# Causal attention: maxima over up to 1024 columns from two pairs of PSUM banks, score stacks of two heads in two partition halves

**Profiler page.** One profiled execution on the slowest core, in us unless ns is written; L12 is line 12 of the kernel. 1 busy time (PEld: TensorE's weight loads), 2 busy tenths in 40 slices (PEclk: granted clock), 3 DMA queues, 4 the chain that ended last, 5 costly groups with the idle time before them and its releaser, 6 DMA issues. The chain is left out here.

```text
span 3058.6 us, 59817 instructions
## 1 busy us (share of the span) xinstructions
PE 2683.0 (88%) x17048; PEld 1981.6 (65%) x17048; DVE 1908.3 (62%) x3913; ACT 1524.8 (50%) x3397; POOL 466.0 (15%) x417
## 2 busy tenths in 40 slices
PE   6699999999999999957785677699999999999980
PEld 5555555555555555536663536588899999999970
DVE  5576666666666666636765373543357777777763
ACT  3256665666666666634443120232356777767750
POOL 0100000000000000006766254370000000000007
PEclk9789999999999999978896798599999999999995
DMA  4511111111111111010000201430126655666635
GB/s 157 157 22 23 22 22 22 22 25 27 23 22 22 22 22 22 11 54 14 14 7 6 27 0 38 163 112 14 58 90 200 204 197 190 194 199 205 195 123 153
DMA packets 147123, 237.08 MB, mean 78 GB/s; under 512 B 14184, under 2 KB 82808, under 8 KB 143760
## 3 DMA queue, kind: packets, MB, share of 16 engines
q1 hardware_dynamic: 125856, 204.27, 23.4%
q0 software_dynamic: 6144, 16.79, 1.7%
q10 hardware_dynamic: 14960, 14.42, 1.4%
HBM read 174.56 MB, written 49.81 MB: 73 GB/s over the span
## 5 line engine op out<-in xcount | busy, mean ns | idle before, releaser
L587 DVE TENSOR_REDUCE maxes<-ps_m 128x1 f32<-128x512 f32 (+3 forms) x1280 | 732.7, 601 | 384.3 <-PE ps_m L694 197.5
L651 ACT ACTIVATE probs<-ps_s 128x512 f32<-128x512 f32 (+1 forms) x1280 | 644.9, 549 | 447.3 <-PE ps_s L711 217.2
L711 PE MATMUL ps_s<-q_stack,k_stack 128*128 128x512 f32 (+1 forms) x1280 | 550.4, 434 | 4.8 <-ACT probs L651 4.6
L691 PE MATMUL ps_m<-k_stack,q_stack 96*128 96x512 f32 (+3 forms) x1280 | 513.9, 406 | 25.5 <-DMA k_stack<-q_k_hi 25.1
L711 PEld LDWEIGHTS ps_s<-q_stack,k_stack 128*128 128x128 f32 x1280 | 245.8, 192 | 295.8 <-ACT probs L651 254.6
L727 PE MATMUL ps_o<-probs,v_stack 128*32 128x512 f32 (+1 forms) x2560 | 339.2, 562 | 0.5 <-ACT probs L651 0.5
L1984 ACT ACTIVATE moe_silu<-ex_ps_g 128x256 f32<-128x256 f32 (+3 forms) x376 | 158.0, 420 | 317.9 <-PE ex_ps_u L142 188.1
L691 PEld LDWEIGHTS ps_m<-k_stack,q_stack 96*128 96x128 f32 x1280 | 253.6, 198 | 49.8 <-issue 25.3
L140 PE MATMUL ex_ps_y<-moe_dnh,moe_hh 128*128 128x256 f32 (+1 forms) x880 | 271.2, 308 | 0.0
L1934 DVE TENSOR_TENSOR moe_h<-moe_silu,ex_ps_u 128x256 f32<-128x256 f32 (+1 forms) x329 | 153.3, 466 | 157.0 <-ACT moe_silu L1984 153.6
L141 PE MATMUL ex_ps_y<-moe_dnl,moe_hh 128*128 128x256 f32 (+1 forms) x880 | 248.3, 282 | 0.0
(11 more groups left out here) (240 smaller groups left out, 5360.7 us busy)
## 6 DMA issues: line engine op xcount, KB each, us to landing
moe_up<-in_w_up SPq DMA_DIRECT2D x80, 768.0 KB, 6.8
moe_up<-in_w_up SPq DMA_DIRECT2D x40, 512.0 KB, 7.0
moe_dn<-in_w_down SPq DMA_DIRECT2D x40, 512.0 KB, 3.8
moe_dn<-in_w_down SPq DMA_DIRECT2D x40, 384.0 KB, 3.2
slots_in<-moe_zero SPq DMA_DIRECT2D x39, 256.0 KB, 2.1
moe_rows<-slots_in SPq DMA_DIRECT2D x39, 256.0 KB, 6.1
slots_out<-moe_y ACTq DMA_DIRECT2D x39, 256.0 KB, 6.9
q_k_hi<-qkh SPq DMA_DIRECT2D x8, 1024.0 KB, 4.2
```

Source lines behind the costliest of these rows:

```text
L587: dve.reduce_max(maxes[:, i, c:c + 1], ps_m[:, (u + x) % 3, 0:w], AX.X).then_inc(max_used, PER_MAX)
L651: act.activation(probs[:, t % (2 * TPC), q0:], ps_s[:, (u + t) % 3, q0:], ACT.Exp, scale=SCALE)\
L691: mm = pe.matmul(ps_m[:, (u + x) % 3, 0:w], q_st[u][0:MROW, i * P:(i + 1) * P], k_st[u][0:MROW, c * CT:c * CT + w], start=True, stop=not d ...
L711: mm = pe.matmul(out[:, q0:], k_st[u][:, kt * P:(kt + 1) * P], q_st[u][:, c * CT + q0:(c + 1) * CT], start=True, stop=diag < 0)
```

**Old kernel.**

- Median of 3 runs: 3061.22 us (3058.17 to 3062.31)
- Profiled execution: 3060.48 us, span 3058.6 us
- Busy over the span: TensorE 2683.0 us (88%), VectorE 1908.3 (62%), ScalarE 1524.8 (50%), GpSimd 466.0 (15%)
- Attention, 800 to 1000 us of the span: TensorE 198.97 of 200 us, VectorE 131.09, ScalarE 122.18, GpSimd 2.02; granted TensorE clock 1.00
- Start of attention: TensorE has nothing from 120 to 140 us, and 6.17 us of work from 140 to 150

**Reference program.**

```python
qkv = (x @ qkv_w + qkv_b).reshape(b, s, 3, h, hd)
q, k, v = (qkv[:, :, 0], qkv[:, :, 1], qkv[:, :, 2])
logits = jnp.einsum('bqhd,bkhd->bhqk', q, k)
causal_mask = jnp.triu(jnp.ones((s, s), bool), 1)
logits = jnp.where(causal_mask, -jnp.inf, logits) * scale
att = jax.nn.softmax(logits, axis=-1)
out = jnp.einsum('bhqk,bkhd->bqhd', att, v).reshape(b, s, d)
```

**Patch.** The stacks of two successive heads lie in the same tensor, in partitions 0 to 63 and 64 to 127, so that the two kinds of score product in one step read different halves; they contract over 48 and 50 rows. The scores for the maxima go to two pairs of banks, and VectorE reduces both banks of a pair at once; where the diagonal lies in a pair, one instruction adds a float32 mask and takes the maximum. The diagonal mask of the exponentials is no longer a product: GpSimd zeroes future keys in the exponentials, once a chunk, and the product with V waits for it. Diagonal tiles are as wide as they need to be. ps_s has two banks. The product with V puts two key tiles by two halves of the queries into the four strips, in two halves of a group, and the sums take two products a chunk. The loops over heads are unrolled, and the stacks are not zeroed.

```diff
+C_MASK = 128
+C_SEL = 1152
...
+    c[:, C_MASK + 2 * CT - P:C_MASK + 2 * CT] = np.where(i[None, :] > i[:, None], MASKED, 0)
+    for side in range(2):
+        for j in range(HD + 1):
+            c[(i // HALF == side) & (i % 32 == j), C_SEL + side * SELW + j] = 1
+            c[(i // HALF == side) & (i % HALF == j if side == 0 else i % 32 == j), C_SEL + (2 + side) * SELW + j] = 1
...
-TILES_OF = [(c, kt, 0 if kt < c * TPC + 2 else CT // 2) for c in range(4) for kt in range((c + 1) * TPC)]
+TILES_OF = [(c, kt, max(kt - c * TPC, 0) * P) for c in range(4) for kt in range((c + 1) * TPC)]
 
 MAXES = [(i, c, min(CT, (i + 1) * P - c * CT)) for i in range(SEQ // P) for c in range(i // TPC + 1)]
+REDUCES = [(i, c, (i + 1) * P - c * CT <= 2 * CT, min(2 * CT, (i + 1) * P - c * CT))
+           for i in range(SEQ // P) for c in range(0, i // TPC + 1, 2)]
+NR = len(REDUCES)
+REDUCE_OF = [[(i, c) for i, c, _, _ in REDUCES].index((i, c // 2 * 2)) for i, c, _ in MAXES]
+REDUCE_AFTER = {max(x for x in range(len(MAXES)) if REDUCE_OF[x] == y): y for y in range(NR)}
+REDUCES_WITH_DIAGONAL = [y for y in range(NR) if REDUCES[y][2]]
+REDUCES_BEFORE = [sum(i < c * TPC for i, _, _, _ in REDUCES) for c in range(5)]
...
+READ_TURNED_AT = {at + 1: c for at, c in TURN_AT.items()}
+O_AT = {CHUNK_END[c] + 2: c for c in range(4)}
...
-PER_MAX = 2
 HEADS = BATCH * H
+HALVES = 2 * GROUPS
 STACK = 3 * HD
-MROW = 96
+SCORED = STACK + 2
+HALF = P // 2
+WIDE = CT // 2
...
-        q_st = [sb(f"q_stack{u}", [P, SEQ], FR) for u in range(3)]
-        k_st = [sb(f"k_stack{u}", [P, SEQ], FR) for u in range(3)]
+        q_st = [sb(f"q_stack{u}", [P, SEQ], FR) for u in range(2)]
+        k_st = [sb(f"k_stack{u}", [P, SEQ], FR) for u in range(2)]
...
-        probs = sb("probs", [P, 2 * TPC, CT])
-        maxes = sb("maxes", [P, SEQ // P, 4])
+        probs = sb("probs", [P, 2 * TPC * CT + CT])
+        max_out = sb("max_out", [P, 2, 2 * CT])
+        maxes = sb("maxes", [P, SEQ // P, 2])
...
-        zeros = sb("att_zeros", [P, CT])
-        ps_m = pb("ps_m", [P, 3, CT])
-        ps_s = pb("ps_s", [P, 3, CT])
-        ps_o = pb("ps_o", [P, CT])
+        ps_m = pb("ps_m", [P, 2, 2 * CT])
+        ps_s = pb("ps_s", [P, 2, CT])
+        ps_o = pb("ps_o", [P, WIDE])
         ps_f = pb("ps_f", [P, CT])
         fin = ps_f[:, 0:SEQ // P * SELW].rearrange("p (t w) -> p t w", w=SELW)
+        fin_pairs = ps_f[:, 0:SEQ // P * SELW].rearrange("p (c h j w) -> p c j h w", h=2, j=2, w=SELW)
...
+        def home(n):
+            return n // 2 % 2, HALF * (n % 2)
...
+            u, at = home(n)
+            first, second, third = (slice(at + j * HD, at + (j + 1) * HD) for j in range(3))
...
+                def drop_future_keys(n, c):
+                    at = CHUNK_END[c] * TPC % (2 * TPC) * CT
+                    pool.wait_ge(p_ready, n * NT + (CHUNK_END[c] + 1) * TPC + START)
+                    diagonal = probs[:, at:at + TPC * (CT + P)].rearrange("p (j w) -> p j w", w=CT + P)[:, :, 0:P]
+                    pool.affine_select(diagonal, diagonal, pattern=[[0, TPC], [1, P]], base=0, channel_multiplier=-1,
+                                       compare_op=ALU.is_ge, fill=0.0).then_inc(p_masked, 1)
...
-                def maximum(n, u, x):
-                    i, c, w = MAXES[x]
+
+                def maximum(n, x):
+                    y = REDUCE_AFTER[x]
+                    i, c, diagonal, w = REDUCES[y]
                     dve.wait_ge(max_ps, n * NT + x + 1 + START)
-                    dve.reduce_max(maxes[:, i, c:c + 1], ps_m[:, (u + x) % 3, 0:w], AX.X).then_inc(max_used, PER_MAX)
+                    scored = ps_m[:, (n * NR + y) % 2, 0:w]
+                    if diagonal:
+                        if n * (SEQ // P) + i >= 2:
+                            dve.wait_ge(max_used, n * NR + REDUCES_WITH_DIAGONAL[i - 2] + (1 if i >= 2 else 1 - NR) + START)
+                        dve.tensor_tensor_reduce(max_out[:, i % 2, 0:w], scored,
+                                                 g.const[:, C_MASK + 2 * CT - w:C_MASK + 2 * CT], 1.0, -3e38, ALU.add,
+                                                 ALU.max, maxes[:, i, c // 2:c // 2 + 1]).then_inc(max_used, 1)
+                    else:
+                        dve.reduce_max(maxes[:, i, c // 2:c // 2 + 1], scored, AX.X).then_inc(max_used, 1)
...
+                    if n * NT + t >= 2 * TPC:
+                        act.wait_ge(pv_done, n * HALVES + t // 2 - TPC + 1 + START)
+                    at = t % (2 * TPC) * CT
+                    act.activation(probs[:, at + q0:at + CT], ps_s[:, t % 2, q0:], ACT.Exp, scale=SCALE)\
                        .then_inc(p_ready, 1)
...
-                def scores_for_max(n, u, x):
+                def scores_for_max(n, x):
                     i, c, w = MAXES[x]
-                    diagonal = (i + 1) * P == c * CT + w
-                    pe.wait_ge(max_used, upto(n, NT * PER_MAX, (x - 2) * PER_MAX) + START)
-                    mm = pe.matmul(ps_m[:, (u + x) % 3, 0:w], q_st[u][0:MROW, i * P:(i + 1) * P],
-                                   k_st[u][0:MROW, c * CT:c * CT + w], start=True, stop=not diagonal)
-                    if diagonal:
-                        mm = pe.matmul(ps_m[:, (u + x) % 3, w - P:w], g.ident_bf[:, :], g.mask_bf[:, 0:P],
-                                       start=False, stop=True)
-                    mm.then_inc(max_ps, 1)
+                    u, at = home(n)
+                    y = n * NR + REDUCE_OF[x]
+                    if y >= 2 and c % 2 == 0:
+                        pe.wait_ge(max_used, y - 1 + START)
+                    pe.matmul(ps_m[:, y % 2, c % 2 * CT:c % 2 * CT + w], q_st[u][at:at + STACK, i * P:(i + 1) * P],
+                              k_st[u][at:at + STACK, c * CT:c * CT + w], start=True, stop=True).then_inc(max_ps, 1)
...
-                def scores(n, u, t):
+                def scores(n, t):
                     c, kt, q0 = TILES_OF[t]
-                    out, diag = ps_s[:, (u + t) % 3], kt - c * TPC
+                    u, at = home(n)
                     pe.wait_ge(mrow_in[c], n * 32 + 32 + START)
-                    pe.wait_ge(p_ready, upto(n, NT, t - 2) + START)
-                    mm = pe.matmul(out[:, q0:], k_st[u][:, kt * P:(kt + 1) * P], q_st[u][:, c * CT + q0:(c + 1) * CT],
-                                   start=True, stop=diag < 0)
-                    if diag >= 0:
-                        w = P * (1 + diag % 2)
-                        mm = pe.matmul(out[:, q0:q0 + w], g.ident_bf[:, :], g.mask_bf[:, 3 * P - w:3 * P],
-                                       start=False, stop=True)
-                    mm.then_inc(s_ps, 1)
-
-                def times_v(n, u, q):
-
-                    pe.wait_ge(p_ready, n * NT + (q + 1) * TPC + START)
-                    if TILES_OF[q * TPC][1] == 0:
-                        pe.wait_ge(o_copied, n * 4 + TILES_OF[q * TPC][0] + START)
-                    for t in range(q * TPC, (q + 1) * TPC):
+                    if n * NT + t >= 2:
+                        pe.wait_ge(p_ready, n * NT + t - 1 + START)
+                    pe.matmul(ps_s[:, t % 2, q0:], k_st[u][at:at + SCORED, kt * P:(kt + 1) * P],
+                              q_st[u][at:at + SCORED, c * CT + q0:(c + 1) * CT], start=True, stop=True).then_inc(s_ps, 1)
+
+                def times_v(n, q, half):
+                    c, first, _ = TILES_OF[q * TPC]
+                    if q in CHUNK_END:
+                        pe.wait_ge(p_masked, n * 4 + c + 1 + START)
+                    else:
+                        pe.wait_ge(p_ready, n * NT + q * TPC + 2 * half + 2 + START)
+                    if first == 0 and half == 0:
+                        pe.wait_ge(o_copied, n * 4 + c + START)
+                    for t in range(q * TPC + 2 * half, q * TPC + 2 * half + 2):
                         c, kt, q0 = TILES_OF[t]
-                        r = 32 * (kt % TPC)
-                        mm = pe.matmul(ps_o[r:r + 32, q0:], v_st[u][:, kt, :], probs[:, t % (2 * TPC), q0:],
-                                       start=kt < TPC, stop=kt >= c * TPC, tile_position=(0, r))
+                        at = t % (2 * TPC) * CT
+                        for side in range(2):
+                            lo, hi = max(q0, side * WIDE), (side + 1) * WIDE
+                            if lo < hi:
+                                r = 32 * (2 * side + kt % 2)
+                                mm = pe.matmul(ps_o[r:r + 32, lo - side * WIDE:], v_st[n % 3][:, kt, :],
+                                               probs[:, at + lo:at + hi], start=kt < 2,
+                                               stop=kt >= c * TPC + 2 * side, tile_position=(0, r))
                     mm.then_inc(pv_done, 1)
 
                 def sums(n, c, turned_read):
-
                     pe.wait_ge(o_copied, n * 4 + c + 1 + START)
                     pe.wait_ge(m_lo, turned_read + START)
                     if c == 0:
```

(211 more changed lines are left out.)

41 lines of the change are left out of this document (6 added, 35 removed).

**Forecast.** TensorE set the pace at some 36.5 us a head; with row halves overlapping, the loop through two score banks takes over at 29.5 us. 7 x 32 = 224 us go from 3,061, giving 2,840 us; range 2,750 to 2,965 us.

**After the run.** Change in run time: +16.7%.

The kernel after the change takes 3569.73 us (median of 4 runs, 3566.26 to 3583.13) against 3061.76 before (4 runs too), a ratio of 1.167 with a 95% interval of 1.164 to 1.170. The change costs 508 us.

What follows compares the result with a forecast made beforehand.

Steps and rivals of the forecast that it cites:

- Row halves run at once: Score products of the two heads in flight overlap in different row halves; each of 40 pairs loses up to 0.25 us.
- Masks gone: TensorE in attention: 32 mask products a head go, about 0.2 us each, some 5 us a head with those that hide.
- sums halved: A chunk's sums on TensorE, 1.02 us for eight records: half the records save 2 us a head.
- V in twice the records: Products with V on TensorE, 0.99 us a group, cut into twice as many records: plus 1 to 2 us a head.
- The sum without overlap: If row halves do not overlap: 33 us a head with waits, 112 us go, 2,950 us in all.
- TensorE down to some 22 us a head: With row halves overlapping, TensorE's work falls from about 31 to some 22 us a head.
- the loop through two score banks: Product, exponential and hand-over at about 1.2 us per two tiles set the pace, some 25 us a head.
- A head of 28 to 30 us: The two-bank loop's some 25 us plus sums, turns and GpSimd's masking, awaited four times a head; 29.5 taken as likeliest.
- The strongest way to the other side: Waits on two banks and GpSimd's masking: two tiles 1.8 us, a head 38.5, 3,125 us; chance of slower 0.07.

**Why the prediction was wrong.**

The prediction forecast 2,840 us, with 29.5 us a head; the kernel took 3569.7, with 52.2. The main cause of the slowdown is TensorE's clock: it is granted at 1.2 GHz (0.50) through nearly all of the attention, where before it ran at 2.4 GHz (1.00). What holds it down is that the score products go over 48 and 50 rows of the stacks, where before they went over 96 and 128, zero rows among them. Three comparisons show it, each with the number of rows as the difference. The kernel before with 48 and 50 rows fell from 1.00 to 0.50 and took 4327.3 us, against 3062.7. The changed kernel with its stacks apart took 3939.1 us at 0.50 over 48 and 50 rows, and 3160.9 us at 1.00 when zero rows filled them to 96 and 128. The changed kernel itself, with its halves filled to 62 and 64 rows by zeros, took 3165.9 us at a clock above 0.9, against 0.53 and 3569.7 us. That last step is 404 of the 508 us lost.

Point by point:

- **The clock, the step that failed.** The prediction priced TensorE's new work by durations at the full clock, and asked only how much work would be left. In its place a head's work was done at half the clock, 53.1 us in most heads. The timeline of the steady state could not warn of this; the start of attention in the kernel before held a hint. There, TensorE's score products were only those over 96 rows for the maxima, and VectorE set the pace. Its windows from the kernel before (stretch, length, busy TensorE, weight loads, VectorE, ScalarE, GpSimd, granted clock, DMA share, GB/s):

```profile
152.00:156.00 4.00, 4.00 (x11) 2.25 (x11) 3.67 (x8) 0.53 (x2) 0.00 (x0) 0.50 0.01 3
...
160.00:164.00 4.00, 4.00 (x10) 2.13 (x10) 3.84 (x9) 1.44 (x2) 0.00 (x0) 0.50 0.00 0
...
172.00:176.00 4.00, 4.00 (x27) 1.99 (x25) 2.93 (x9) 3.05 (x7) 0.00 (x0) 1.00 0.45 93
```

  From 148 to 168 us TensorE is listed as busy for 3.93 to 4.00 of every 4 us, at 0.50; the clock rises about 171 us, after the products for the exponentials, over 128 rows, come in at 166.84 and before the first with V at 172.87. So a full busy share did not go with a full clock even there. The Trainium skill, "TensorE: Matmul & The Clock Gate", section "What's actually happening", says that the gate passes half or all of the clock, by how busy TensorE has been. The two levels agree with the trace. The busy share does not: in the kernel before with fewer rows it was 200.00 of 200 us at 0.50, and with zero rows in separate stacks 177 of 200 at 1.00. The measurement decides.
- **Row halves run at once: right.** Both score products of a pair start at the same time, 0.33 us a pair at full clock, against 0.52 before, a gain of 0.19 us where up to 0.25 was reckoned. The Trainium skill, "TensorEngine Tiling (Array Packing)", section "Key Properties", states that different tiles of the array work in parallel; the trace agrees. It helps at half clock too: with the stacks apart the kernel is 369 us slower.
- **Masks gone, sums halved, V in twice the records: near the reckoning, as far as measured.** At full clock the sums took 0.57 us a chunk instead of 1.02, and the two halves of a V group 1.22 us (2 x 0.61) instead of 0.99, 2.3 us a head more where 1 to 2 were reckoned. No run took away the masks alone. The sum without overlap, 33 us a head, was too low: with the stacks apart, zero rows added and the clock at 1.00, a head took 39.1 us. Of these, 3.6 are TensorE's wait for ScalarE's copy of a finished chunk, and TensorE was listed as busy for 176.8 of 200 us, 34.6 a head, where 31 were reckoned.
- **TensorE down to some 22 us a head, so that the loop through two score banks, at 1.2 us per two tiles, takes over: wrong at full clock too.** With the rows filled to 62 and 64 and the copy moved up (2953.9 us), two tiles took 1.28 us at the shortest. That is near the figure by luck, as it is TensorE's own work back to back, not the loop. Twenty of these, four sums (0.53) and four turns of the maxima (0.20) make up to 28.5 us of a head's 32.75, an estimate from the starts in that run. The rest is short waits, 1.8 us for VectorE's maxima and 1.1 for exponentials among them. TensorE, listed as busy for 190 of 200 us, still set the pace.
- **A head of 28 to 30 us: too low even at full clock.** Two terms were off. TensorE's wait for ScalarE's copy of a finished chunk, which the change puts behind two exponentials of the next group, was not in the sum; it costs 5.2 us a head, and with it a head took 37.7 us at best, over the 36.7 of before. Without it a head took 32.75 us, and the 3 us still over 29.5 come of TensorE's own work, up to 28.5 us where 22 were reckoned, and of its short waits. GpSimd's masking, which was in the sum, cost only 0.7 us a head.
- **The strongest way to the other side, 3,125 us, named waits on two banks and masking.** The kernel ended on that side, but by the clock. With the rows filled and the late copy left in, the kernel took 3165.9 us, near that figure, but the waits were for the copy and the clock was not quite back; that the figures lie close is chance.

Rows are not the whole account of the clock. With the copy moved up over 48 and 50 rows (3363.0 us) and no pause left, it stayed at 0.50 for twenty heads, and then was at 1.00 for about two heads of every five, with the same products. Over 62 and 64 rows, taking the pauses away brought it from between 0.91 and 0.97 to 1.00. What set off the late rises stays open, and no run lies between 50 and 62 rows.

**What to carry to other kernels.**

Price TensorE's work at the clock that it will be granted, not at the one in the profile's rows of before: here fewer rows in its products went with half the clock while the busy share stayed near full, so read the granted clock beside the busy share in every stage. Fewer rows saved no time in a product (with the stacks apart, 512 columns lay 0.43 us before the next product over 48 rows at 0.50, and 0.24 over 96 at 1.00, about the same per granted cycle), and zero rows that look like waste were worth 404 us. When a change speeds up the engine that set the pace, look for what it now waits for in program order, here a copy two exponentials late, 5.2 us a head.

**What the runs showed of the hardware that was not expected.**

- The granted clock depended on the rows that score products go over, with all else alike, and rows of zeros counted: 0.50 over 48 and 50 rows, 1.00 over 96 and 128; in row halves 0.53 over 48 and 50, 0.94 over 62 and 64 (400 to 600 us). The rows did not fix it alone: late in attention some heads over 48 and 50 rows ran at 1.00, once TensorE had no pause left.
- TensorE listed as busy for 200.00 of 200 us kept 0.50 for the whole attention (4327.3 us in all), while 177 of 200 us kept 1.00 (3160.9 us).
- One instruction on VectorE that adds a mask and takes a maximum was as fast as a plain maximum: 1,225 ns against 1,222 for 1024 columns (means from 300 to 1100 us). A short record of about 80 ns follows it to read the result.
